# Gate stages of a graph network: messages of the first stage gathered by node number, and lookups of row numbers moved between stages

**Profile.** How to read it: one execution, slowest core, us unless ns; L and a number is a source line. 1 busy time by engine, 2 the same in 40 slices (tenths; PEclk the granted TensorE clock), 3 DMA queues, 4 the chain that set the end, 5 groups by cost and what they waited for, 6 DMA issues and landing times. The chain is left out here.

```text
span 7147.9 us, 87321 instructions
## 1 busy us (share of the span) xinstructions
PE 4878.7 (68%) x17674; PEld 2709.3 (38%) x17674; DVE 4030.0 (56%) x10589; ACT 2761.6 (39%) x5430; POOL 4414.4 (62%) x4557
## 2 busy tenths in 40 slices
PE   6000066599999998760397407655989977699996
PEld 1000044455455454440134302244545544444443
DVE  7100011177788887761587708687547767645554
ACT  0000011174564644750006300097227745556664
POOL 5777677617347075447471375576747768647777
PEclk6555555599999999985558755555999988899998
DMA  2000044465565655993297726698989977623221
GB/s 52 1 1 2 10 154 153 150 218 162 178 219 173 222 183 185 370 338 85 67 137 267 273 49 105 125 307 274 368 300 349 354 251 228 201 88 95 93 93 65
DMA packets 841873, 1240.90 MB, mean 174 GB/s; under 512 B 154794, under 2 KB 340939, under 8 KB 841480
## 3 DMA queue, kind: packets, MB, share of 16 engines
q1 hardware_dynamic: 727848, 1057.27, 45.9%
q0 software_dynamic: 113760, 180.91, 9.4%
HBM read 643.58 MB, written 595.35 MB: 173 GB/s over the span
## 5 line engine op out<-in xcount | busy, mean ns | idle before, releaser
L607 DVE TENSOR_TENSOR T_xh<-T_p,lin_b 128x512 f32<-128x512 f32 x98 | 67.7, 691 | 1099.5 <-PE T_p L589 1099.5
L582 PE MATMUL T_t<-ident,T_xh 128*128 128x128 f32 x392 | 109.1, 434 | 785.6 <-DMA T_xh<-in_x 785.6
L1117 POOL DMA_INDIRECT att_msg<-table_rw,place_src x392 | 399.7, 1020 | 366.5 <-DVE att_msg L1197 241.4
L1318 POOL DMA_INDIRECT node_dram<-place_node,place x392 | 404.1, 1031 | 137.8 <-issue 137.8
L618 POOL DMA_INDIRECT table_xh<-T_xh,place x392 | 384.0, 980 | 135.7 <-issue 101.8
L2102 POOL DMA_INDIRECT out_x<-F_out,place_node x392 | 393.6, 1004 | 111.2 <-issue 110.6
L1444 ACT ACTIVATE Y_elu_ex<-Y_x,place_bn 128x512 f32<-128x512 f32 x196 | 160.6, 820 | 637.8 <-DMA Y_x<-turned_b 322.7
L685 POOL DMA_INDIRECT G_msg<-table_xh,place_src x200 | 238.9, 1195 | 229.3 <-PE G_m L711 142.7
L2121 PE MATMUL F_h<-F_x4T,ffn 128*128 128x512 f32 x784 | 373.7, 608 | 8.4 <-DMA F_x3T<-turned_d 8.4
L582 PEld LDWEIGHTS T_t<-ident,T_xh 128*128 128x128 f32 x392 | 70.6, 217 | 813.5 <-DMA T_xh<-in_x 794.9
L685 POOL DMA_INDIRECT G_msg<-table_ra,place_src x200 | 237.1, 1185 | 229.3 <-PE G_m L711 121.3
(11 more groups left out here) (360 smaller groups left out, 14604.0 us busy)
## 6 DMA issues: line engine op xcount, KB each, us to landing
turned_a<-G_out SPq DMA_DIRECT2D x196, 256.0 KB
table_ra<-G_rows_o SPq DMA_DIRECT2D x196, 256.0 KB
table_rw<-N_out SPq DMA_DIRECT2D x98, 264.0 KB
table_rw<-Y_out SPq DMA_DIRECT2D x98, 264.0 KB, 4.4
turned_c<-M_res SPq DMA_DIRECT2D x100, 256.0 KB
Y_x<-turned_c SPq DMA_DIRECT2D x100, 256.0 KB
C_part<-share SPq DMA_DIRECT2D x100, 256.0 KB
G_rows_in<-table_xh SPq DMA_DIRECT2D x98, 256.0 KB
```

The lines of the kernel that those rows point to most:

```text
L1117: pool.indirect_dma_start(out=T.msg[:, t, :], out_offset=None, in_=rows, in_offset=bass.IndirectOffsetOnAxis(ap=R.src[:, t:t + 1], axis=0) ...
L1318: pool.indirect_dma_start(out=R.node_dram, out_offset=bass.IndirectOffsetOnAxis(ap=R.place[:, b, q:q + 1], axis=0), in_=R.node[:, b, q:q + ...
```

**Timings so far.**

| | before |
|---|---|
| time, median of 2 runs | 7145.48 us |
| the profiled execution's own time | 7149.66 us |
| its span | 7147.9 us |
| TensorE (PE) busy | 4878.7 us, 68% of the span |
| VectorE (DVE) busy | 4030.0 us, 56% |
| ScalarE (ACT) busy | 2761.6 us, 39% |
| GpSimd (POOL) busy | 4414.4 us, 62% |
| mean granted TensorE clock | 0.772 |

**Computes.**

```python
def _L0_gnn_ref(x, lin_w, lin_b, weight, w_ih, w_hh, b_ih, b_hh, edge_index):
    h = x @ lin_w.T + lin_b
    src, dst = (edge_index[0], edge_index[1])
    n_nodes = h.shape[0]
    for i in range(weight.shape[0]):          # 3 layers
        m = h @ weight[i]
        agg = jax.ops.segment_sum(m[src], dst, num_segments=n_nodes)
        h = gru_cell(agg, h, w_ih, w_hh, b_ih, b_hh)
    return h
...
x = _layernorm(x + _L0_gnn_ref(x, ..., edge_index), axis=-1)
x = _layernorm(x + _L1_gnn_ref(x, ..., edge_index), axis=-1)   # attention, twice
x = _layernorm(x + _L2_gnn_ref(x, ..., edge_attr_32), axis=-1) # convolution, twice
x = _layernorm(x + _L3_gnn_ref(x, ..., edge_index), axis=-1)   # maximum, feed-forward
```

**Modification.**

`embed` also stores its product in node order, as 98 plain transfers of 256 KB into the table `rb` (which is not in use until G1 writes it). G0 gathers its messages from `rb` by the sources' own numbers, which `find_places` brings to columns (`R.source`) beside the numbers by which they are found in `place_dram` (`R.source_place`). The 200 lookups of `R.src` leave `find_places`: 110 stand in G0, behind the gathers of the first four A blocks and ahead of the rest, and 90 stand in G1, ahead of all its gathers. `R.src2` and the multiplication that made it are gone. The diff, cut to its core:

```diff
                 pool.indirect_dma_start(out=R.place[:, t // 4, t % 4:t % 4 + 1], out_offset=None, in_=R.hole_dram,
                                         in_offset=bass.IndirectOffsetOnAxis(ap=want_c[:, t // 4, t % 4:t % 4 + 1], axis=0),
                                         bounds_check=SLOTS - 1, oob_is_err=False).then_inc(looked_up, 16)
-            pool.wait_ge(stored, 16)
-            for t in range(ET):
-                pool.indirect_dma_start(out=R.src[:, t:t + 1], out_offset=None, in_=R.place_dram,
-                                        in_offset=bass.IndirectOffsetOnAxis(ap=src_c[:, t // 2, t % 2:t % 2 + 1], axis=0),
-                                        bounds_check=NPOS - 1, oob_is_err=False).then_inc(holes_in, 16)
-            pool.wait_ge(holes_in, 16 * ET)
-            pool.wait_ge(cleared, 4)
-            pool.tensor_scalar(R.src2[:, :], R.src[:, :], 2, None, ALU.mult).then_inc(doubled, 1)
-            pool.wait_ge(doubled, 1)
 
         @block.vector
         def _(dve):
...
             link(dve.tensor_scalar(sb_[:, :], ints[:, 0, :], 7, None, ALU.arith_shift_right))
             link(dve.tensor_copy(fields[:, 1, :], hi_i[:, :]))
             link(dve.tensor_copy(fields[:, 2, :], lo_i[:, :]))
+            link(dve.tensor_copy(fields[:, 4, :], f[:, 0, :]))
             link(dve.tensor_copy(f[:, 0, :], sa[:, :]))
             link(dve.tensor_copy(f[:, 1, :], sb_[:, :]))
             link(dve.scalar_tensor_tensor(out=fields[:, 3, :], in0=f[:, 0, :], scalar=float(NT), in1=f[:, 1, :], op0=ALU.mult, op1=ALU.add))
...
             link(dve.tensor_tensor(run[:, :], enum_f[:, :], run[:, :], ALU.subtract))
             link(dve.scalar_tensor_tensor(out=fields[:, 0, :], in0=last[:, :], scalar=float(GONE), in1=run[:, :], op0=ALU.mult, op1=ALU.add))
             dve.sem_inc(fielded, 1)
-            for i, out in enumerate((hole_c, hi_c, lo_c, src_c)):
+            for i, out in enumerate((hole_c, hi_c, lo_c, R.source_place, R.source)):
                 dve.wait_ge(turned, i + 1)
                 dve.tensor_copy(out[:, :, 0:1].rearrange("p q o -> p (q o)"), turn_ps[i][:, 0:EQ]).then_inc(columns, 1)
                 dve.tensor_copy(out[:, :, 1:2].rearrange("p q o -> p (q o)"), turn_ps[i][:, P:P + EQ]).then_inc(columns, 1)
-            dve.wait_ge(columns, 8)
+            dve.wait_ge(columns, 10)
 
             def pick(at, kind):
                 i = at.slot(DEEP)
...
             pe.wait_ge(summed, 1)
             pe.matmul(pre_ps[0:EQ, 0:1], tri[0:EQ, 0:EQ], run[:, 2 * P - 1:2 * P], start=True, stop=True).then_inc(prefixed, 1)
             pe.wait_ge(fielded, 1)
-            for i in range(4):
+            for i in range(5):
                 pe.transpose(turn_ps[i][:, 0:EQ], fields[:, i, 0:P], C.ident[0:EQ, 0:EQ])
                 pe.transpose(turn_ps[i][:, P:P + EQ], fields[:, i, P:2 * P], C.ident[0:EQ, 0:EQ]).then_inc(turned, 1)
 
...
         p_ps = [st.bank(f"p{i}") for i in range(2)]
         loaded = [st.sem(f"loaded{i}") for i in range(DEEP)]
         put = [st.sem(f"put{i}") for i in range(DEEP)]
+        stored = [st.sem(f"stored{i}") for i in range(DEEP)]
+        issued = st.sem("issued")
         turned, copied, multiplied, added = (st.sem(n) for n in ("turned", "copied", "multiplied", "added"))
         block = st.block()
         segments = [("N", NBLK - 1), ("L", 1)]
...
                 i = at.slot(DEEP)
                 if at.c >= DEEP:
                     sp.wait_ge(put[i], at.turn(DEEP, 64))
+                    sp.sem_inc(issued, 1)
+                    sp.wait_ge(stored[i], at.turn(DEEP, 16))
                 if kind == "L":
                     first = (NBLK - 1) * W
                     sp.dma_start(xh[i][:, 0:whole, D:2 * D],
...
                     sp.dma_start(xh[i][:, :, D:2 * D],
                                  A["x"][bass.ds(at.of(W), W), :].rearrange("(i p) d -> p i d", p=P)).then_inc(loaded[i], 16)
 
-            flow(sp, segments, (0, load))
+            def store(at, kind):
+                i = at.slot(DEEP)
+                after(sp, added, at, 1, 1)
+                sp.dma_start(natural[bass.ds(at.of(W), W), :].rearrange("(i p) d -> p i d", p=P), xh[i][:, :, 0:D]).then_inc(stored[i], 16)
+
+            flow(sp, segments, (DEEP - 1, load), (0, store))
+            wait_all(sp, stored, 16)
 
         @block.tensor
         def _(pe):
...
                 pool.wait_ge(put[i], 64 * ((NBLK - i + DEEP - 1) // DEEP))
 
 
-def gru(nc, C, R, name, layer, own, own_rows, messages, hT_out, rows_out):
+def gru(nc, C, R, name, layer, own, own_rows, messages, message_rows, hT_out, rows_out, places=None):
+
+
 
 
 
...
                 after(pool, turned, a, 1, 1 - DEEP)
                 for q in range(4):
                     pool.indirect_dma_start(out=msg[i][:, q, :], out_offset=None, in_=messages,
-                                            in_offset=bass.IndirectOffsetOnAxis(ap=R.message_rows[:, 4 * a.c + q:4 * a.c + q + 1], axis=0),
+                                            in_offset=bass.IndirectOffsetOnAxis(ap=message_rows[:, 4 * a.c + q:4 * a.c + q + 1], axis=0),
                                             bounds_check=messages.shape[0] - 1, oob_is_err=False).then_inc(gathered[i], 16)
 
+            def look_up(t):
+                pool.indirect_dma_start(out=R.src[:, t:t + 1], out_offset=None, in_=R.place_dram,
+                                        in_offset=bass.IndirectOffsetOnAxis(ap=R.source_place[:, t // 2, t % 2:t % 2 + 1], axis=0),
+                                        bounds_check=NPOS - 1, oob_is_err=False).then_inc(looked_up, 16)
+
+            first, last, early = places or (0, 0, 0)
             pool.wait_ge(low, 1 + DEEP)
-            for a in range(AB):
+            for a in range(early):
+                gather(At(a))
+            for t in range(first, last):
+                look_up(t)
+            if last > first:
+                pool.wait_ge(looked_up, 16 * (last - first))
+            for a in range(early, AB):
                 gather(At(a))
 
         @block.tensor
...
             return ctx.enter_context(nc.sbuf_tensor(name, shape, dt))
 
         self.place, self.node = sb("place", [P, NBLK, 4], I32), sb("place_node", [P, NBLK, 4], I32)
-        self.src, self.src2 = sb("place_src", [P, ET], I32), sb("place_src2", [P, ET], I32)
+        self.src = sb("place_src", [P, ET], I32)
+        self.source, self.source_place = sb("source", [P, EQ, 2], I32), sb("source_place", [P, EQ, 2], I32)
         self.logits, self.stats = sb("place_logits", [P, 8, 2 * HEADS, ET // 8]), sb("place_stats", [P, NBLK, 6])
         self.cols, self.bn = sb("place_cols", [P, len(COLS)]), sb("place_bn", [P, 4])
         self.gate_b, self.lin_b, self.minus_half = sb("gate_b", [P, 4]), sb("lin_b", [P, D]), sb("minus_half", [P, 4])
...
             prepare_weights(nc, A, C, R)
             R.keep = gates.enter_context(nc.sbuf_tensor("keep", [P, SLOTS + 2], BF16))
             find_places(nc, A, C, R)
-            embed(nc, A, C, R, xh)
-            R.message_rows = R.src2
-            gru(nc, C, R, "G0", 0, xh, True, xh.rearrange("n (g d) -> (n g) d", g=2), ta, ra)
-            R.message_rows = R.src
-            gru(nc, C, R, "G1", 1, ta, False, ra, tb, rb)
-            gru(nc, C, R, "G2", 2, tb, False, rb, ta, ra)
+            embed(nc, A, C, R, xh, rb)
+            gru(nc, C, R, "G0", 0, xh, True, rb, R.source[:, :, :].rearrange("p q h -> p (q h)"), ta, ra, (0, 110, DEEP))
+            gru(nc, C, R, "G1", 1, ta, False, ra, R.src, tb, rb, (110, ET, 0))
+            gru(nc, C, R, "G2", 2, tb, False, rb, R.src, ta, ra)
         norm_project(nc, C, R, xh, ra, ta, tb, rw)
         cols = [R.cols[:, i:i + 1] for i in range(6)]
         with ExitStack() as attention:
```

More of the change, by code:

```diff
@@ L315, in find_places @@
         hi_i, lo_i, sa, sb_ = (st.sb(n, [EQ, 2 * P], I32) for n in ("hi_i", "lo_i", "sa", "sb"))
-        fields = st.sb("fields", [EQ, 4, 2 * P])
+        fields = st.sb("fields", [EQ, 5, 2 * P])
         keep_row = st.sb("keep_row", [EQ, 2 * P], BF16)
@@ L328, in find_places @@
         hi_c, lo_c = st.sb("hi_c", [P, EQ, 2]), st.sb("lo_c", [P, EQ, 2])
-        hole_c, src_c = st.sb("hole_c", [P, EQ, 2], I32), st.sb("src_c", [P, EQ, 2], I32)
+        hole_c = st.sb("hole_c", [P, EQ, 2], I32)
         slot_row = st.sb("slot_row", [P, AB, 4], I32)
@@ L338, in find_places @@
         want_c = st.sb("want_c", [P, NBLK, 4], I32)
-        turn_ps = [st.bank(f"turn{i}") for i in range(4)]
+        turn_ps = [st.bank(f"turn{i}") for i in range(5)]
         count_ps, pre_ps, pre2_ps = st.bank("count"), st.bank("pre_"), st.bank("pre2_")
@@ L345, in find_places @@
                                 "prefixed2", "placed", "turned2", "columns2"))
-        doubled = st.sem("doubled")
-        kept, issued, holes_out, holes_in, stored, looked_up, tri0 = (
-            st.sem(n) for n in ("kept", "issued", "holes_out", "holes_in", "stored", "looked_up", "tri0"))
```

(11 more changed lines are left out.)

**Estimate beforehand.** GpSimd was taken to bound the kernel during the lookups and in `embed`. Terms: -269 (lookups) + 2 (turned columns) + 5 (store) + 15 (G0) + 12 (G1) = -235 us, so 6910 us, range 6870 to 6965 us.

**Effect.** Change in run time: -3.8%.

The changed kernel takes 6872.18 us (median of 2 runs, 6871.09 to 6873.26) against 7145.48 us before. The ratio is 0.9622, with a 95% interval of 0.9606 to 0.9637, so 273.3 us less.

A forecast was written before the change was run, and what follows sets the result against it.

The forecast's parts named there:

- The main cause: Ahead of `embed`: 200 GpSimd lookups, no other engine working; with last landing and multiplication about 269 us leave the path.
- the doubling: End of `find_places`: the multiplication behind the lookups, 0.7 us, leaves the path.
- one more pair of turned columns: In `find_places`: the only work taking the lookups' place, about 2 us.
- nearly free in the gate stages: G0, G1: 110 lookups (147 us) and 90 (120 us) just fit GpSimd's idle 142.7 and 121.3 us.
- The step that failed: G0: at 1.53 us a lookup the fifth block starts 25 us late; 15 us allowed.
- lateness there is hardly made good: A blocks: GpSimd issues 125 gathers in 200 us and TensorE is busy throughout, so lost time is hardly regained.
- G1 was sized rightly: G1: at 1.53 us a lookup, some 20 us late; 12 us allowed.
- The pace of a lookup: G0 and G1: 1.33 us each, or 1.53 us as gathers there took 1.19 us busy rather than 1.0.
- The store in `embed`: `embed`: 25.7 MB more, some 50 GB/s, leaves room as GpSimd's scatters are the limit; 5 us allowed.
- The strongest way to no gain: Stores hold up `embed`'s scatters through the same DMA engines: 260 us more, gate stages lose 45 us, time 7183 us.

**Why the prediction was right, and what it mis-sized.**

**The main cause** was forecast and is shown. Ahead of `embed` GpSimd made 200 lookups of 128 row numbers while no other engine worked (TensorE, VectorE and ScalarE 0.00 us busy in those 263 us). Taking them away brought `embed`'s first load from 877.9 to 608.2 us, 269.7 us earlier; the prediction had -269 for the lookups with their last landing and the doubling, and +2 for one more pair of turned columns. With the lookups alone put back the kernel took 7125.62 us: 253.4 of the 273.3 us were gone.

**They are nearly free in the gate stages**, because GpSimd stood idle there for 142.7 us in G0 and 121.3 us in G1 while TensorE worked through the blocks without edges. With all 200 in G0 the kernel took 6987.2 us and TensorE waited 119.4 us in one piece. So a lookup costs next to nothing as long as GpSimd is back in time for the fifth block of gathered messages, and its full 1.3 to 1.5 us beyond that.

**The step that failed** is how lateness was priced. The prediction held that GpSimd would come back to the gathers late, that in the blocks with edges "lateness there is hardly made good", and it allowed 15 us for that in G0. GpSimd did come back late, at 1306.3 us; the moment at which TensorE released it before is 1566.2 us, which is 1294.2 us in the changed kernel's time, so 12 us late. G0 grew by only 0.3 us (501.3 to 501.6). I had treated the release of a buffer as the deadline. The deadline is the moment at which TensorE has used up the four blocks gathered ahead, less the time that the fifth needs. (Turning a block is the first that TensorE does with it; then its buffer is free again.) TensorE turned these four at 1292.6, 1296.5, 1300.4 and 1306.9 us and from there takes 6.4 to 6.5 us a block, so it wanted the fifth at about 1313.3 us. This is GpSimd in order of time at that place in the changed kernel:

```profile
1302.83 1.00 POOL L694 DMA_INDIRECT place_src<-place_dram,source_place  x1 [0.30 <-issue]
1306.28 0.99 POOL L689 DMA_INDIRECT G_msg<-table_rb,source  x1 [2.45 <-DMA place_src<-place_dram,source_place]
1307.58 1.00 POOL L689 DMA_INDIRECT G_msg<-table_rb,source  x1 [0.30 <-issue]
1308.88 1.00 POOL L689 DMA_INDIRECT G_msg<-table_rb,source  x1 [0.30 <-issue]
1310.56 1.49 POOL L689 DMA_INDIRECT G_msg<-table_rb,source  x1 [0.68 <-issue]
```

The four gathers of the fifth block are out by 1312.1 us, and TensorE turned it at 1313.6 us:

```profile
1306.88 0.60 PE L727 MATMUL G_m<-ident,G_msg 128*128 128x128 f32 x4
...
1313.61 0.66 PE L727 MATMUL G_m<-ident,G_msg 128*128 128x128 f32 x4
...
1320.44 0.66 PE L727 MATMUL G_m<-ident,G_msg 128*128 128x128 f32 x4 [0.16 <-DMA G_msg<-table_rb,source]
```

From beginning that block to turning it passed 7.3 us, so GpSimd had to be back by about 1306 us, 12 us behind the release, and it was. TensorE's matmuls waited 0.2 us for gathers in the rest of G0. That 110 lookups fit to within a few tenths of a us is luck: the prediction reckoned with a window of 142.7 us, and they took it up and these 12 us as well. That lateness isn't made good once TensorE waits for a block did hold: with all 200 lookups in G0 a wait of 119.4 us made G0 122.3 us longer.

**G1 was sized rightly, in part by luck.** The prediction had GpSimd some 20 us late there and allowed 12 us; it lost 11.3. The 12 us are 0.6 of the 20, without a reason given for that share, and the same share of 25 us gave the 15 us for G0, where it failed. With four blocks gathered ahead of G1's lookups, as in G0, the stage took 459.0 us and thus stayed long: GpSimd began the fifth block at 1796.0 us, 19.6 us behind the release (1776.4 us in that kernel's time) and 7.8 us behind the last moment at which the block would still have come in time. TensorE waited 7.7 us, and then ran at a lower granted clock (0.68 on average from 1803 to 1811 us), which made the next block 2.6 us slower: together 10.3 of the 10.5 us. In the changed kernel, whose lookups stand ahead of all gathers of G1, two waits of 8.7 us and 2.1 us at the lower clock make 10.8 of the 11.3 us. Taking 14 of the 90 lookups out of the stage gave back 448.5 us, without a wait for a gathered block (one run). TensorE has next to no idle time in the rest of the stage, so a wait is lost for good.

**The pace of a lookup** was bounded by two values, 1.33 and 1.53 us. In G0 it was 1.38 us (1152.3 to 1304 us for 110), in G1 1.49 us. The busy time of one rises with VectorE's: 0.996 us with VectorE idle, 1.08 us in G0 (VectorE busy 0.77 of the stretch), 1.19 us in G1 (0.85). In `embed` the DMA share rose from 0.45 to 0.62 with VectorE busy 0.13, and a scatter stayed at 0.97 to 0.98 us, which speaks against the traffic as the cause; but while the lookups ran the share was higher, 0.70 in G0 and 0.74 in G1. With all 200 lookups in G0, those issued while TensorE waited took 1.30 us each again, and as VectorE stood idle then and the DMA share was 0.02, this doesn't tell the two apart either. The Trainium skill, "SBUF — State Buffer", section "Who interferes with whom", calls the pair of ports that VectorE and GpSimd share an exclusive lock, for which among others a VectorE instruction with two inputs in SBUF and a GpSimd instruction that reads SBUF contend. The traces agree in direction, by the busy times just given; no run here took VectorE's operations alone away, so the cause isn't shown.

**The store in `embed`** was given 5 us and cost none: with it alone the kernel took 7136.67 us against 7144.15. The argument that GpSimd's scatters pace that stage held, since from the first to the last they took 502.2 us with the store alone and without it. In the changed kernel they took 499.7 us, at 973 instead of 980 ns each; the same shorter stretch shows with the lookups put back and not with the store alone, so it comes with the rest of the change, and why isn't shown. The strongest way to no gain that the prediction named, the stores holding up the scatters through the same DMA engines, didn't happen, though the DMA share of the stage rose from 0.45 to 0.62. The Trainium skill, "DMA: Bandwidth & Descriptors", section "Issuing engines are not separate DMA queues", says that transfers of all issuing engines run on the same 16 DMA engines and interleave. The trace agrees as far as it goes: it counts SyncE's transfers (34.2% of 16 engines' time from 600 to 1125 us) and GpSimd's (26.1%) on the same engines, and together they left room.

**What no term had**: the stages behind G2 took 4290.2 us instead of 4304.6 in the two first profiles. A second profile of the kernel before took 4297.8 us there, so about half is spread between executions; the rest stays open. These 14 us, 15 us too much for G0, 7 us too much for `embed`, 3 us too little for the lookups (269.7 against 267 us) and 2 us in G1 and G2 make up the 41 us by which the profiled spans fell further (276.4 us) than the forecast 235. By the medians it is 38 us, as the profiled execution of the kernel before was 4.2 us above its median and that of the changed kernel 1.1 us above its own.

**What to carry to other kernels.**

When a helper stage keeps one engine busy and all others idle, look for later stages in which that engine stands idle and the results aren't yet needed; work moved there costs nothing up to a limit that can be computed. The limit isn't the moment at which a buffer is released, but the one at which the consumer has used up all that was gathered ahead, less the time to issue and land the next block: here four blocks, used up in 20.7 us, less 7.3 us for the fifth, and less 1.6 us between the first turn and the release, left 12 us, and 12 us of lateness cost 0.3. Beyond that limit each us of lateness was a us of waiting, and each of the two waits above 7 us cost some 2.5 us more, as the clock fell behind it. Judge such a move by the length of each stage rather than by the total; one run here gave the wrong theory's total with the right theory's stage.

**What was not expected of the hardware.**

A transfer issued by GpSimd with 128 addresses cost it about the same 1.30 us in two stages that moved very different amounts: 0.996 us busy and 0.30 us idle for 128 numbers of 4 bytes, 0.98 us and about as much idle for 128 rows of 1 KB. Adding 50 GB/s of plain stores beside the scatters didn't lengthen them at a DMA share of 0.62.

A wait of TensorE cost more than its length. The granted clock was 1.00 (2.4 GHz) before; behind a wait of 7.7 us two matmuls of 128x512 took 1.92 us instead of 1.02 at first, which is about what the lower level (0.50, 1.2 GHz) makes of them, the mean from 1803 to 1811 us was 0.68, and the next block came 2.6 us late; behind a wait of 119.4 us the next block came 2.4 us late (8.87 instead of 6.46 us).
